# Projection weights cast on loading in every block, and the scalar operations of VectorE moved ahead

## What was changed

SyncE no longer loads projection weights, and there is no `wps`. GpSimd's queue loads and casts all 16 of them in each of the 4 blocks, in its own order with its loads of `ob`. On VectorE the scalar operations stand behind the statistics of the first row tile.

```diff
-    dwps = nc.dram_tensor("wps", [16, 128, 2048], BF16, kind="Internal")
...
     def cast(n):
 
-        return entries[n][0] == 0 and entries[n][1] in ("qk", "v", "wo")
+        return entries[n][1] in ("qk", "v", "wo")
...
-                    "qk": lambda: dwps.ap()[wp_index(kind, i)], "v": lambda: dwps.ap()[wp_index(kind, i)],
-                    "wo": lambda: dwps.ap()[wp_index(kind, i)],
                 }[kind]()
-                dst = ring[n % NR][:]
-                if kind in ("qk", "v", "wo"):
-                    dst = dst.bitcast(BF16)
-                e.dma_start(dst, src).then_inc(s_R[n % NR], 16)
+                e.dma_start(ring[n % NR][:], src).then_inc(s_R[n % NR], 16)
...
-                    e.wait_ge(s_wps, 16 * 16)
...
             e.wait_ge(s_x[1], 16)
-            for n, (b, kind, i) in enumerate(entries):
-                if b == 0 and kind in ("qk", "v"):
-                    load_cast(n)
-
-            e.wait_ge(p_w1, 1)
-            for i in range(16):
-                e.dma_start(dwps.ap()[i], dwp.ap()[i]).then_inc(s_wps, 16)
             for b in range(NB):
+                for n in range(at[b, "qk", 0], at[b, "v", 3] + 1):
+                    if cast(n):
+                        load_cast(n)
                 for half in range(2):
-                    if b == 0:
-                        load_cast(at[0, "wo", 2 * half])
-                        load_cast(at[0, "wo", 2 * half + 1])
+                    load_cast(at[b, "wo", 2 * half])
+                    load_cast(at[b, "wo", 2 * half + 1])
                     for tt in range(4):
...
-            for t in range(4):
-                own = ln_stat(t, xb0[t], s_x[t], 16)
-                if t:
-                    ln_norm(t - 1, xb0[t - 1])
-            ln_norm(3, xb0[3])
-            conv0(0)
-            conv0(1)
+            own = ln_stat(0, xb0[0], s_x[0], 16)
             e.wait_ge(s_const, 48)
             e.tensor_scalar(sg[:], sc[:], 0.0, 2.0, op0=ALU.is_ge, op1=ALU.mult).then_inc(v_own, 1)
...
             e.tensor_scalar_mul(sg[:, 0:1], sg[:, 0:1], 0.5).then_inc(v_scal, 1)
             e.tensor_scalar_mul(sg[:, 1:2], sg[:, 1:2], H2_SCALE).then_inc(v_scal, 1)
+            for t in range(1, 4):
+                own = ln_stat(t, xb0[t], s_x[t], 16)
+                ln_norm(t - 1, xb0[t - 1])
+            ln_norm(3, xb0[3])
+            conv0(0)
+            conv0(1)
```

More of the change, by code:

```diff
@@ L142, in build_nc @@
     s_k0b = [sem(f"dma_k0b{i}") for i in range(4)]
-    s_wps = sem("dma_wp_cast")
     s_ob = [sem(f"dma_ob{i}") for i in range(4)]
```

## What the kernel has to compute

```python
xn = layernorm(x)
# attention, 16 heads of 64, rope, causal window of 250
q, k, v = split(xn @ in_proj_w.T)             # in_proj_w 3072 x 1024 f32
attn = softmax(mask(rope(q) @ rope(k).T / 8))
s = (attn @ v) @ out_proj_w.T                 # 1024 x 1024 f32
# three dense layers: 2048 -> 4096 -> 4096 -> 1024
h = concat([xn, -xn])
h = relu(s0 * h @ sign(k0)) * 2
h = relu(s1 * h @ sign(k1)) * 2
h = s2 * h @ sign(k2)
out = x + s * silu(h)
```

## The kernel as it stood

| | |
|---|---|
| time, median of 3 runs | 1724.67 us (1710.87 to 1726.11) |
| profiled execution | 1712.13 us |
| its span, slowest core | 1710.5 us |
| PE busy | 1603.2 us (94%) |
| VectorE, ScalarE, GpSimd busy | 41%, 38%, 2% |
| DMA, mean | 145 GB/s |
| `ring<-wp` (cast by GpSimd's queue) x16 | median 8.4 us from issue to landing |
| `ring<-wps` (SyncE's queue) x48 | median 3.3 us |
| `wps<-wp` (the copies) x16 | median 46.3 us, issued between 142.2 and 150.1 us |

### One profiled run, no edit

The page is one execution under the profiler, slowest core; times in us unless marked ns, Lnnn a source line. Parts: engine busy times, 40 slices in busy tenths (PEclk is TensorE's granted clock), DMA queues, the critical chain, the costliest instruction groups (busy, mean ns, idle before and its releaser), DMA issues.

```text
span 1710.5 us, 33302 instructions; the slowest of 8 cores (1704.5 to 1710.5 us)
## 1 busy us (share of the span) xinstructions
PE 1603.2 (94%) x12160; PEld 1076.5 (63%) x12160; DVE 702.6 (41%) x1663; ACT 645.6 (38%) x1232; POOL 35.4 (2%) x68
## 2 busy tenths in 40 slices
PE   3999049999999999999999999999999999999998
PEld 1447037888544478888644468888844448888853
DVE  3777026665125543333215553333413553333312
ACT  2226026676112244554302235454411234444411
POOL 0001000000000000000000000000000000000000
PEclk9999569999999999999999999999999999999999
DMA  8778975666453344434443344344444334343342
GB/s 216 170 190 164 132 191 189 220 205 214 116 171 108 110 148 137 137 130 143 136 148 127 108 136 139 131 140 136 134 135 151 114 113 132 125 132 129 125 131 78
DMA packets 69469, 247.75 MB, mean 145 GB/s; under 512 B 8512, under 2 KB 8640, under 8 KB 69056
## 3 DMA queue, kind: packets, MB, share of 16 engines
q1 hardware_dynamic: 63936, 220.46, 38.8%
q0 software_dynamic: 5376, 25.17, 9.3%
HBM read 220.43 MB, written 50.33 MB: 158 GB/s over the span
## 4 chain that ended last, share of the span: by engine, by line
PE 90%; DMA 6%; another core or an unknown queue 1%; issue 1%; DVE 1%; SPq 0%; ACT 0%; DVEq 0%; ACTq 0%
PE ps L665 45%; PE ps L689 13%; PE ps L565 13%; PE ps L592 6%; PE ps L578 3%; PE ps L542 3%; DMA ring<-k 2%; PE ps L510 2%; DMA w1s<-ring 2%; PE ps L525 2%; PE ps L494 2%; DMA k0b<-k0b 2%; PE ps L479 0%; ACT wS L777 0%
## 5 line engine op out<-in xcount | busy, mean ns | idle before, releaser
L665 PE MATMUL ps<-h,ring 128*128 128x256 f16 x6400 | 766.5, 274 | 2.5 <-DVE ring L910 2.5
L665 PEld LDWEIGHTS ps<-h,ring 128*128 128x128 fp8e4 x6400 | 617.9, 98 | 101.0 <-issue 21.4
L760 ACT ACTIVATE P<-T,mng 128x384 f16<-128x384 f32 (+2 forms) x256 | 149.9, 586 | 278.9 <-DVE mng L1086 278.9
L1086 DVE CUSTOM_DVE_ANT_0 T<-ps,mask 128x384 f32<-128x384 f32 (+2 forms) x256 | 126.4, 530 | 309.8 <-PE ps L494 309.5
L565 PE MATMUL ps<-xn,ring 128*128 128x512 f16 x1024 | 232.0, 381 | 8.2 <-ACT h L814 8.2
L689 PE MATMUL ps<-ring,h 128*128 128x512 fp8e4 x1024 | 224.4, 379 | 0.0
L565 PEld LDWEIGHTS ps<-xn,ring 128*128 128x128 fp8e4 x1024 | 100.4, 98 | 130.2 <-issue 10.3
L814 ACT ACTIVATE h<-ps,sg 128x512 f16<-128x512 f32 x128 | 87.8, 687 | 250.5 <-PE ps L565 229.4
L689 PEld LDWEIGHTS ps<-ring,h 128*128 128x128 f16 x1024 | 99.5, 98 | 118.8
L769 ACT ACTIVATE P<-P,rec 128x384 f16<-128x384 f16 (+2 forms) x128 | 76.3, 596 | 134.8 <-DVE rec L1108 134.8
L592 PE MATMUL ps<-xn,ring 128*128 128x512 f16 x512 | 122.4, 385 | 4.2 <-DMA ring<-wp 4.2
(11 more groups left out here) (71 smaller groups left out, 1096.9 us busy)
## 6 DMA issues: line engine op xcount, KB each, us to landing
ring<-w1s SPq DMA_DIRECT2D x168, 512.0 KB, 3.5
ring<-k SPq DMA_DIRECT2D x64, 512.0 KB, 4.1
ring<-wps SPq DMA_DIRECT2D x48, 512.0 KB, 3.3
w1s<-ring SPq DMA_DIRECT2D x32, 512.0 KB, 7.7
w1s<-wS SPq DMA_DIRECT2D x24, 512.0 KB, 7.9
ring<-w0s SPq DMA_DIRECT2D x24, 512.0 KB, 4.2
xb<-x SPq DMA_DIRECT2D x16, 512.0 KB, 5.9
ring<-wp POOLq DMA_DIRECT2D x16, 512.0 KB, 8.4
```

The source lines that it names most:

```text
L665: ins = e.matmul(ps[bk][:, ab * 256:ab * 256 + 256], w[:, (ab * 16 + kc) * 128:(ab * 16 + kc) * 128 + 128], h1[:, form * HF + kc * 256:for ...
L760: e.activation(Pb[n % 2][:, cs], Tb[n % 2][:, cs], AF.Exp, bias=mng[:, col:col + 1], scale=-1.0, accum_out=sums[:, col:col + 1]).then_inc( ...
L1086: e.tensor_tensor_reduce(Tb[n % 2][:, hh * 384 + f:hh * 384 + 384], ps[4 + hh][:, f:384], mask[:, f:384], scale=-0.125, scalar=3.0e38, op0 ...
```

## Measured

Change in run time: -3.9%.

| | before | after |
|---|---|---|
| time, median | 1717.77 us (1709.01 to 1726.11, 4 runs) | 1651.49 us (1639.29 to 1663.29, 4 runs) |
| ratio to before | | 0.9614, 95% interval 0.9499 to 0.9729 |
| profiled execution, its span | 1712.13, 1710.5 us | 1639.8, 1638.2 us |
| PE busy | 1603.2 us (94%) | 1599.0 us (98%) |
| median landing of `ring<-wp`, `w1s<-ring` | 8.4, 7.7 us | 6.3, 7.1 us |

Two of the four runs of each kernel were longer than its other two (1724.7 and 1726.1 us against 1709.0 and 1710.9 before; 1663.2 and 1663.3 us, with two cores at a granted clock of 0.98, against 1639.3 and 1639.8 after), which is why both medians lie above the profiled executions and the interval is wide.

What follows compares the result with a forecast made beforehand. The prediction took TensorE to bound the kernel nearly everywhere, busy 1603 of 1710 us. Its terms, 62 + 2 + 8 - 2 = 70 us off the profiled 1712, gave 1642; it forecast 1643 us, range 1624 to 1664.

Steps and rivals of the forecast that it cites:

- The 66.4 us wait ends with the copies: Block 0, second stage's first strip: without the sixteen copies to wps, TensorE's 66.4 us wait goes but for about 4 us.
- About 2.4 us of slow start behind the wait: Block 0, second stage at 240 us: 54 matmuls took 8.4 us, later groups 6.0, so 2.4 us would be saved.
- The scalars moved ahead give 8 us: Before ScalarE's first relu: 8.2 us wait and about 2 us of lower clock go, some lost again; 8 us counted.
- The 48 added casting loads cost 2 us: Blocks 1 to 3: casting loads land in 8.4 us, not 3.3, but the ring's lead leaves a 2 us charge.
- Sum: Whole kernel: 62 + 2 + 8 - 2 = 70 us off.
- The strongest way to the other side: GpSimd's in-order queue exposes 5.1 us for each of 48 casts, 245 us, giving about 1885 us; chance of slower 0.02.

## Afterwards

### Why the prediction was right, and where a term was not

Main cause, shown: the 16 copies of projection weights from DRAM to DRAM filled the DMA engines just when block 0's second stage loads byte weights and stores their differences. TensorE stood still for 66.4 us behind a chain of a store of 36.7 us, 20.2 us of waiting for a second store, and a load of 34.8 us. With the copies put back into the changed kernel, read by nobody, the span was 1710.6 us against 1638.2, and the wait 67.2 us. With 8 copies it was 1669.7 us and 29.5 us. The stage with the stall gave 70.6 of the 72.3 us.

- **The 66.4 us wait ends with the copies.** Right, in mechanism and nearly in size. The prediction took it from their issue at 142 to 150 us and the idle TensorE from 173 to 240. It kept 4 us of a short wait; 2.2 us are left in all. The two transfers in the chain were expected back at about 8 us and the load landed near 160 us; the load now takes 7.8 us and lands at 168.5, and the store is off the chain. The step of 20.2 us between them was not spoken of, and went as well.
- **About 2.4 us of slow start behind the wait.** Near: of the 70.6 us that the second stage of block 0 gave, 66.2 are waiting, which leaves 4.4 for lower clock and small gaps.
- **The scalars moved ahead give 8 us.** This is the term that was mis-sized: where they act, ahead of the second stage of block 0, they gave 1.2 to 1.7 us. The wait of 8.2 us for ScalarE's first relu did go, but a wait of 6.6 us for VectorE's rope of q took its place, and the second stage of block 0 began 1.7 us earlier than before. With the scalars alone put back it began 1.2 us later; the whole span was then 4.4 us longer, of which part can be a difference between measurements, since the kernel before too was about 3 us slower beside that run. VectorE works in order, and ahead of both the scalars and the rope stood the weight differences of group 1, for whose `k0b` transfer it waited until 36.5 us. The scalars were one victim of that wait and the rope the next. The prediction named the weights of group 1, landing at 36 us, as a risk, and took 2 of 10 us off for them, where more than 8 were lost.
- Moving those weight differences behind the rope did not shorten the time either: group 1 started 8 us earlier, and on the slowest core the transfer for group 3, 13.8 us long, took it back (span 1638.3 us against 1638.2; 2.2 us less in the mean of the eight cores). On that core VectorE's order decided only which group waits.
- **The 48 added casting loads cost 2 us.** They cost none: from the start of block 0's last layer to the end, both kernels take 1272.8 us. The argument, that a ring of seven buffers issues each load well ahead of its reader, fits this. As an estimate from the share of GpSimd's queue, each needs 3.1 us of the engines ((14.1% of 1638.2) - (9.3% of 1710.5) + 76.3 for the copies, over 48) where a copy needed 4.8.
- **Sum.** 70 us forecast, 72.3 us measured in the spans: the stage of the stall gave 70.6 in place of 64, the start 1.7 in place of 8, the loads cost 0 in place of 2. So two errors of 6 us each cancelled, and that the sum came so near is luck. The forecast of 1643 us stands against 1639.8 us for the profiled execution and a median of 1651.5 us.
- **The strongest way to the other side** (each cast exposed by 5.1 us) did not occur: TensorE waits for a projection weight only once, 2.8 us for the very first, and did so before (4.2 us).

How the copies hold the other queue back shows in the counts of packets. While copies were queued (150 to 225 us), both queues moved 480 packets, those of the copies 2.4 us of an engine each and SyncE's 0.19; with plain copies in place of casting ones, at 1.4 us a packet, it was 345 and 346 in 40 us. So the queue with small packets gets one turn for each large packet of the other, and is held back until these run out. What is not settled is what smaller packets would save: no run changed the size of a copy's packet at the same number of bytes. By the turns they should hold the other queue back less, but this is argued and not shown.

### What to carry to other kernels

A transfer that nobody waits for is not free: price it by its time on the DMA engines (share of its queue x stretch / count), look at which stretch it falls in, and ask what else must be moved there. Here 4.8 us per copy came back nearly one to one as TensorE's idle time, where the same weights, cast anew in each block, cost nothing in stretches at a DMA share of 0.44 to 0.57. Compare the packets of the queues too: here a queue of small packets got one turn for each large packet of the other. And when a wait on an in-order engine is taken away, look at what stands ahead of it: if that is itself waiting for a transfer, the wait only changes its name.

### What the runs showed of the hardware

- A cast copy from DRAM to DRAM (1 MB read, 512 KB written) took 4.8 us of all 16 engines, a plain one of 512 KB 2.8 us, and a casting load of the same 1 MB into SBUF, by the estimate above, 3.1 us.
- Under 16 queued copies a 512 KB store took 36.7 us and a load 34.8, where 7 and 4 us are the medians of after; with a copy issued every 11 to 23 us the transfers on the chain took 7 to 16 us.
- Two queues with work at the same time moved packets one for one: 480 and 480 in 75 us with packets of 2.4 and 0.19 us, 345 and 346 in 40 us with copies' packets of 1.4 us. The queue of small packets had 6% of the engines' time in the first case and 19% in the second.
- TensorE's granted clock averaged 0.53 in the stall of before, near its lower level of 1.2 GHz, and the first 54 matmuls behind it took 8.4 us against 6.0 later.
